# Combining batch 2 of a mixture-of-experts layer with diagonal matrices on TensorE, with new engine orders

**Profile.** One profiled execution on the slowest core, in us unless ns is written; L12 is line 12 of the kernel. 1 busy time (PEld: TensorE's weight loads), 2 busy tenths in 40 slices (PEclk: granted clock), 3 DMA queues, 4 the chain that ended last, 5 costly groups with the idle time before them and its releaser, 6 DMA issues.

```text
span 119.3 us, 2427 instructions
## 1 busy us (share of the span) xinstructions
PE 105.0 (88%) x812; PEld 80.6 (68%) x812; DVE 83.8 (70%) x230; ACT 75.8 (64%) x189; POOL 55.3 (46%) x117
## 2 busy tenths in 40 slices
PE   0399999997959999999989977999989999989970
PEld 0143544432636666978978956998979999979870
DVE  0049566977499797987699893488965379897840
ACT  4025889950298878859976243799996986233900
POOL 4036092100036636595389898879853000001940
PEclk9999999999999999999999999999999999999999
DMA  2999999992000000000000000000000000000003
GB/s 69 342 419 423 429 405 301 329 306 79 8 0 0 3 0 5 0 3 0 0 5 0 0 5 0 0 0 0 0 8 3 0 0 5 0 0 0 5 5 96
DMA packets 6320, 9.71 MB, mean 81 GB/s; under 512 B 544, under 2 KB 4768, under 8 KB 5792
## 3 DMA queue, kind: packets, MB, share of 16 engines
q1 hardware_dynamic: 5776, 9.25, 22.5%
q10 hardware_dynamic: 528, 0.26, 0.8%
HBM read 9.25 MB, written 0.26 MB: 80 GB/s over the span
## 4 chain that ended last, share of the span: by engine, by line
PE 48%; POOL 18%; DVE 17%; issue 6%; DMA 4%; ACT 3%; SPq 1%; POOLq 0%; DVEq 0%; ACTq 0%
PE score_ps L834 6%; PE score_ps L770 6%; PE score_ps L758 6%; DMA x_sb<-in_x 4%; PE score_ps L930 4%; PE turn_ps L845 4%; PE head_ps L855 3%; PE misc_ps L876 3%; DVE won L1360 3%; DVE work L1363 3%; PE score_ps L826 3%; ACT probs L534 3%; POOL rstd L366 2%; PE score_ps L749 2%; PE turn_ps L948 2%
## 5 line engine op out<-in xcount | busy, mean ns | idle before, releaser
L427 POOL TENSOR_TENSOR probs<-probs,rinv 128x512 f32<-128x512 f32 x16 | 16.7, 1049 | 18.3 <-DVE rinv L1251 18.3
L534 ACT ACTIVATE probs<-score_ps,negmax 128x128 f32<-128x128 f32 x64 | 17.7, 393 | 7.0 <-DVE negmax L1238 6.9
L930 PE MATMUL score_ps<-xfT,w_sb 128*128 128x128 f32 x128 | 17.0, 277 | 0.0
L930 PEld LDWEIGHTS score_ps<-xfT,w_sb 128*128 128x128 f32 x128 | 15.5, 192 | 0.0
L604 ACT ACTIVATE probs<-score_ps 128x512 f32<-128x512 f32 x16 | 9.4, 598 | 8.3 <-PE score_ps L930 8.2
L433 POOL TENSOR_SCALAR ctx_sb<-ident,gate 128x128 f32<-128x128 f32 x8 | 4.7, 609 | 19.1 <-DVE gate L1440 19.1
L749 PE MATMUL score_ps<-ctxk_sb,wk_sb 128*128 128x512 f32 x16 | 8.8, 698 | 5.3 <-DMA ctxk_sb<-in_ctx_t 5.0
L1238 DVE TENSOR_REDUCE negmax<-score_ps 128x4 f32<-128x512 f32 x16 | 10.6, 677 | 2.6 <-PE score_ps L834 2.5
L1249 DVE TENSOR_REDUCE rsum<-probs 128x4 f32<-128x512 f32 x16 | 10.8, 673 | 0.8 <-ACT probs L534 0.8
L834 PEld LDWEIGHTS score_ps<-kT_sb,qT_sb 64*128 64x128 f32 x128 | 8.1, 187 | 4.2 <-issue 4.2
L834 PE MATMUL score_ps<-kT_sb,qT_sb 64*128 64x128 f32 x128 | 10.6, 293 | 0.0
(11 more groups left out here) (182 smaller groups left out, 218.7 us busy)
## 6 DMA issues: line engine op xcount, KB each, us to landing
ctx_sb<-in_ctx SPq DMA_DIRECT2D x4, 1024.0 KB, 11.6
w_sb<-in_w SPq DMA_DIRECT2D x1, 1024.0 KB, 7.7
wk_sb<-in_w_k SPq DMA_DIRECT2D x2, 256.0 KB, 3.9
wv_sb<-in_w_v SPq DMA_DIRECT2D x1, 512.0 KB, 6.3
wq_sb<-in_w_q SPq DMA_DIRECT2D x1, 512.0 KB, 11.0
wo_sb<-in_w_o SPq DMA_DIRECT2D x1, 512.0 KB, 16.5
ctxk_sb<-in_ctx_t ACTq DMA_DIRECT2D x1, 256.0 KB, 4.2
x_sb<-in_x SPq DMA_DIRECT2D x1, 256.0 KB, 4.8
```

The source lines that it names most:

```text
L427: nc.gpsimd.tensor_tensor(probs[:, i % PB], probs[:, i % PB], rinv[:, i, :].unsqueeze(2).to_broadcast([P, 4, T]), ALU.mult).then_inc(scale ...
L534: a = nc.scalar.activation(probs[:, i % PB, j, :], score_ps[i % 4][:, j * T:(j + 1) * T], ACT.Exp, bias=negmax[:, i, j:j + 1])
L930: mm = nc.tensor.matmul(score_ps[k % 2][:, (2 * e2 + f) * T:(2 * e2 + f + 1) * T], w1_sb[:, 2 * ep + e2, f * P:(f + 1) * P], xfT[:, b, :], ...
```

**Timings so far.**

- time, median of 3 runs: 121.71 us (lowest 120.84)
- the profiled execution's own time: 121.1 us
- its span: 119.3 us, 2427 instructions
- PE busy: 105.0 us, 88%
- DVE busy: 83.8 us, 70%
- ACT busy: 75.8 us, 64%
- POOL busy: 55.3 us, 46%
- chain that ended last, by engine: PE 48%, POOL 18%, DVE 17%, issue 6%, DMA 4%, ACT 3%

**Computes.**

```python
x = x + xattn(layernorm(x), ctx, ctx)     # 16 heads of 64, causal mask of -10000
x = x + attn(layernorm(x))                # exp, sigmoid and cumsum along the rows, see the kernel
# mixture of experts: E = 8 experts, T = 512 tokens, cap = T // E = 64
xt = layernorm(x).reshape(T, D)
probs = softmax(xt @ Wg)
_, top_idx = top_k(probs.T, cap)          # each expert takes its 64 best tokens
# a token goes to its best expert among those that took it, else to its best expert
weights = take_along_axis(probs, tok2exp[:, None], axis=1)[:, 0]
for e in range(E):
    gate = where(tok2exp == e, weights, 0.0)
    out = out + gate[:, None] * (gelu(xt @ W1[e]) @ W2[e])
x = x + out
```

**Change tried.** Batch 2 gives all eight answers to `combine` (before: four), so DVE does four fewer `add_answer`, ACT fills four more diagonals and TensorE runs four more combine steps. The copy of batch 2's first four answers out of PSUM (`expert_out(2, 0)`) moves from ACT to DVE, between two rounds of the routing; the second four are copied by ACT. The second `probE` copy moves from DVE to ACT. DVE and not ACT turns five of the 16 attention units (before: three), the banks of small PSUM results are dealt out anew, and the step lists of PE, ACT, DVE and POOL are reordered from the attention to the end.

```diff
-    PE_EXPERTS = (8, 8, 4, 0)
+    PE_EXPERTS = (8, 8, 8, 0)
...
-        TURN_DVE = (2, 10, 14)
+        TURN_DVE = (1, 2, 8, 13, 15)
...
-        rows_ps = (misc_ps, misc_ps, misc_ps, misc_ps)
-        turn2_ps = (misc_ps, misc_ps, head_ps, misc_ps)
-        gate_ps = (misc_ps, misc_ps, head_ps, misc_ps)
-        mix_ps = (misc_ps, head_ps, misc_ps, head_ps)
-        turn3_ps = (misc_ps, head_ps, misc_ps, misc_ps)
-        logit_ps = (misc_ps, head_ps, misc_ps, misc_ps)
-        picked_ps = (head_ps, misc_ps)
+        rows_ps = (misc_ps, misc_ps, misc_ps, head_ps)
+        turn2_ps = (misc_ps, misc_ps, misc_ps, head_ps)
+        gate_ps = (misc_ps, misc_ps, misc_ps, misc_ps)
+        mix_ps = (misc_ps, misc_ps, misc_ps, misc_ps)
+        turn3_ps = (head_ps, head_ps, misc_ps, head_ps)
+        logit_ps = (head_ps, head_ps, misc_ps, head_ps)
+        picked_ps = (misc_ps, misc_ps)
...
# POOL, common
-                norm3(2)
-                post_oar(3)
+                post_oar(3)
+                norm3(2)
                 post_x1b(3)
                 norm3(3)
...
# PE, common, from the third turn of the experts' input on
+                post_proj(3)
+                hidden(6)
                 post_turn3(2)
-                post_proj(3)
+                answer(4)
                 post_logits(2)
-                answer(4)
-                hidden(6)
                 answer(5)
                 post_turn3(3)
+                answer(6)
+                post_logits(3)
                 hidden(7)
                 post_probs(0)
-                post_logits(3)
                 hidden(8)
-                answer(6)
+                post_probs(1)
                 hidden(9)
-                post_probs(1)
                 answer(7)
+                hidden(10)
                 answer(8)
-                hidden(10)
+                hidden(11)
                 answer(9)
-                hidden(11)
+                hidden(12)
                 answer(10)
-                hidden(12)
+                hidden(13)
                 answer(11)
-                hidden(13)
+                hidden(14)
                 answer(12)
-                hidden(14)
-                answer(13)
                 post_picks()
                 hidden(15)
+                answer(13)
                 answer(14)
                 answer(15)
+                combine(1, 0)
+                combine(2, 0)
...
# DVE, common, the end
                 top_round(6)
+                expert_out(2, 0)
                 top_round(7)
                 choose()
                 gates()
-                add_answer(2, 4)
                 add_answer(3, 0)
-                add_answer(2, 5)
                 add_answer(3, 1)
-                add_answer(2, 6)
                 add_answer(3, 2)
-                add_answer(2, 7)
                 add_answer(3, 3)
...
```

More of the change, by code:

```diff
@@ L246, in left @@
             return (proj_act, j // 3 + 1) if j % 3 == 0 else (proj_dve, j - j // 3)
-        TURN_DVE = (2, 10, 14)
+        TURN_DVE = (1, 2, 8, 13, 15)
+        TURN_ACT = (0, 3, 4, 5, 7, 6, 9, 10, 11, 12, 14)
         def turner(i):
-            on_dve = sum(1 for k in range(i + 1) if k in TURN_DVE)
-            return (pt_dve, on_dve) if i in TURN_DVE else (pt_act, i + 1 - on_dve)
+            return (pt_dve, TURN_DVE.index(i) + 1) if i in TURN_DVE else (pt_act, TURN_ACT.index(i) + 1)
         def unit(i):
@@ L448, in common @@
                     scale(11)
+                    scale(12)
                 norm2(0)
                 if attention:
-                    scale(12)
                     scale(13)
+                    scale(14)
                 norm2(1)
                 if attention:
-                    scale(14)
+                    scale(15)
                 gate_products(0)
                 gate_levels(0)
-                if attention:
-                    scale(15)
                 sums_by_gates(0)
+                gate_products(1)
                 shifted_products(0)
-                gate_products(1)
+                gate_levels(1)
                 post_oar(0)
-                gate_levels(1)
+                sums_by_gates(1)
                 post_x1b(0)
-                sums_by_gates(1)
                 shifted_products(1)
@@ L469, in common @@
                 norm3(0)
+                norm2(3)
                 post_oar(1)
+                gate_products(2)
                 post_x1b(1)
-                norm2(3)
-                gate_products(2)
                 gate_levels(2)
+                sums_by_gates(2)
                 norm3(1)
-                sums_by_gates(2)
                 shifted_products(2)
@@ L479, in common @@
                 post_oar(2)
+                gate_levels(3)
                 post_x1b(2)
-                gate_levels(3)
                 sums_by_gates(3)
                 shifted_products(3)
+                post_oar(3)
                 norm3(2)
-                post_oar(3)
                 post_x1b(3)
@@ L637, in common @@
                     exps(4)
-                    turned(1)
                     exps(5)
                     exps(6)
+                    exps(7)
                 heads_out(0)
                 if attention:
-                    exps(7)
                     turned(3)
@@ L647, in common @@
                     turned(4)
+                    exps(10)
                     turned(5)
-                    exps(10)
+                heads_out(1)
+                if attention:
+                    exps(11)
+                    turned(7)
+                    turned(6)
+                    exps(12)
                 heads_out(2)
                 if attention:
[L652 to L655, removed]
                     exps(13)
                 heads_out(3)
-                post_input(0)
                 if attention:
-                    turned(8)
                     turned(9)
@@ L663, in common @@
                     exps(15)
-                heads_out(4)
+                post_input(0)
+                if attention:
+                    turned(10)
+                    turned(11)
                 post_key_gate(0)
                 post_other_gates(0)
-                if attention:
-                    turned(11)
-                post_input(1)
+                heads_out(5)
                 if attention:
                     turned(12)
-                    turned(13)
                 post_key_gate(1)
                 post_other_gates(1)
+                if attention:
+                    turned(14)
                 heads_out(6)
-                if attention:
-                    turned(15)
                 heads_out(7)
                 norm2(2)
-                norm3(0)
-                post_input3(0)
+                post_input(2)
                 post_key_gate(2)
@@ L687, in common @@
                 post_key_gate(3)
+                norm3(1)
+                post_other_gates(3)
                 gelu(2)
-                post_other_gates(3)
-                post_input3(1)
                 gelu(3)
+                gelu(4)
                 post_router(1)
-                gelu(4)
                 gelu(5)
+                post_prob(1)
+                gelu(6)
                 post_router(2)
-                gelu(6)
+                post_router(3)
+                post_prob(2)
                 gelu(7)
-                post_router(3)
+                post_probE(1)
                 gelu(8)
+                gelu(9)
                 expert_out(1, 1)
-                gelu(9)
                 gelu(10)
-                expert_out(2, 0)
                 gelu(11)
@@ L706, in common @@
                 gelu(13)
+                expert_out(2, 1)
                 gelu(14)
                 gelu(15)
+                diagonal(0, 0)
                 diagonal(2, 0)
-                diagonal(0, 0)
+                diagonal(0, 1)
                 diagonal(2, 1)
-                diagonal(0, 1)
+                diagonal(0, 2)
                 diagonal(2, 2)
-                diagonal(0, 2)
+                diagonal(0, 3)
                 diagonal(2, 3)
-                diagonal(0, 3)
                 diagonal(0, 4)
+                diagonal(2, 4)
                 diagonal(0, 5)
+                diagonal(2, 5)
                 diagonal(0, 6)
+                diagonal(2, 6)
                 diagonal(0, 7)
+                diagonal(2, 7)
             masked_keys_vanish = read_flag(act)
@@ L985, in common @@
                     turn_probs(2)
+                    score_set(4, 0)
                 if attention:
@@ L990, in common @@
                 if attention:
-                    score_set(4, 0)
+                    score_set(4, 1)
                     turn_probs(3)
-                    score_set(4, 1)
+                    score_set(5, 0)
                     turn_probs(4)
-                    score_set(5, 0)
-                    turn_probs(5)
+                    score_set(5, 1)
                 if attention:
@@ L1001, in common @@
                 if attention:
```

(166 more changed lines are left out.)

**Effect.** Change in run time: +1.4%.

The kernel after takes 122.89 us (median of 4 runs, 122.36 to 123.35), the kernel before 121.28 us. The ratio is 1.014, with a 95% interval from 1.010 to 1.018: slower by about 1.4%, and so by less than 2%. One of the four executions of the kernel before took 267.09 us and is left out of the ratio.

What follows compares the result with a forecast made beforehand. From the attention on, TensorE was taken to bound the kernel, with DVE's routing chain beside it taking just as long. 1.5 us more behind post_probs(1), less 0.9 and 0.9 before it, made -0.3 us: 121.4 us, between 119.7 and 123.4.

Steps and rivals of the forecast that it cites:

- three terms of the sum: 1.5 us more after post_probs(1), 0.9 us less for one block fewer before it, 0.9 us less for removed waits.
- the gain ahead of the routing: Before post_probs(1) ends: 0.9 us for one block fewer and 0.9 us for waits removed by the new order.
- one block fewer ahead of post_probs(1): On PE ahead of post_probs(1): one hidden block less to run, a gain of 0.9 us.
- waits that the new order can remove: Ahead of post_probs(1): at most two PE waits of 0.7 us each; 0.9 us counted for these and smaller ones.
- PE's two waits of 0.7 us: PE waiting for the third output projection's heads and the first batch's normalised rows; at most these two could be removed.
- the copy of batch 2's answers: Between two routing rounds: costs DVE up to 0.69 us, the departing probE copy returns about 0.2; post_picks wait grows 0.4 us.
- the block that now stands behind the picks: After post_picks: one block more adds 0.9 us, of which some 0.6 us was lost before to diagonals not yet filled.
- What stands behind post_probs(1): From post_probs(1) to the kernel's end: about 1.5 us more, from added combine steps, routing copy and moved block.
- 0.9 + 0.4 + 0.9 - 0.6: After post_probs(1): four combine steps 0.9, longer post_picks wait 0.4, block behind the picks 0.9, less 0.6 already lost.
- PE's wait at the picks: At post_picks, still behind twelve blocks: PE's wait for the routing's selection was to grow by 0.4 us.
- The four gated additions that DVE is spared: On DVE near the end: hidden behind PE, so sparing them gives nothing.
- The other side: Gates and recurrence's output products share one bank; four waits of some 0.7 us give 124.3 us; slower by over 2%: 0.11.

**Why the prediction had the direction wrong, though the time lay in its range.**

The forecast was 121.4 us, no change that matters with a small gain, between 119.7 and 123.4 us. Measured were 122.89 us, a loss of 1.4% (ratio 1.010 to 1.018). That the time still lies in the range is owed to the range's width; of the three terms of the sum, 1.5 - 0.9 - 0.9 = -0.3 us, one did not come at all.

**The main cause** of the loss is the work that the change adds at the end of TensorE's list: four more products with diagonals, and the waiting for diagonals that are not yet filled. Where PE was kept busy in the middle with products that nobody reads, so that its clock stayed full, the new order took 1.0151 times the kernel before with the added steps, and 1.0003 times (0.997 to 1.0035) with four of batch 2's answers given back to DVE. In the old order, too, all eight diagonals gave 1.016. The traces show 1.13 us of it: the closing run of combine steps took 4.48 us with 20 steps and 5.61 us with 24, of which 4 x 0.223 = 0.89 us are PE's own pace and 0.24 us waits for the last diagonals of batch 2. The timed ratios ask for 1.5%, some 1.8 us; their intervals leave at least 0.8%, about 1 us, so the two agree within the noise. Of the rest above 1.13 us, 0.32 us in the two profiled executions stand ahead of the attention, where the lists are the same; what is left was not traced to a step.

The whole account, from the start of the copy of the queries (the last step ahead of the attention) to the end of the last combine step, in four profiled executions whose clock was full until then:

| stretch, us | before | new order, batch 2 half by DVE | the same, PE kept busy | new order, all eight diagonals, PE kept busy |
|---|---|---|---|---|
| to the end of post_probs(1), the second step that hands probabilities to the routing | 67.06 | 66.52 | 66.50 | 66.50 |
| to post_picks, where PE takes the routing's selection | 11.51 | 11.87 | 11.87 | 11.87 |
| to the first combine step | 3.40 | 4.09 | 4.08 | 4.08 |
| the combine steps | 4.93 | 4.48 | 4.48 | 5.61 |
| sum | 86.90 | 86.96 | 86.93 | 88.06 |

**The step that failed is the gain ahead of the routing.** The forecast counted 0.9 us for one block fewer ahead of post_probs(1), and 0.9 us for waits that the new order can remove, 1.8 us in all. The traces show 67.06 - 66.50 = 0.56 us: less than the one block of 0.89 us, so the second 0.9 us did not come, and some 0.3 us of the first went too. PE's two waits of 0.7 us were removed, and in their place it waited, in the kernel after, 1.2 us for batch 2's normalised rows, 0.5 us for their turned copy and 0.5 us for the first expert input. The 1.2 us hang on POOL, which makes the factors for those rows in a list that has hardly a break there (busy for 7.05 of the 8 us from 68 to 76). When these factors were put three products earlier in that list, the wait fell from 1.2 to 0.3 us, another of 0.6 us came, and the ratio was 1.015. The two waits of 0.5 us stayed in that run, so they hang on something else: they are round trips from PE over a copy on ACT or DVE and back, with nothing between them in PE's new list. No run put another step between them. The error was to take a wait that a new order may remove for a wait that is removed: the work that PE waited for had not become less, and steps that depend on each other now stood side by side.

**The 0.56 us that were won were not kept.** Without the added steps the new order lost as much again behind post_probs(1): 0.36 us on the way to the picks, for the copy of batch 2's answers on DVE, and 0.68 us for the block that now stands behind the picks, less 0.45 us in the combine steps, whose diagonals had more time to be filled. So it came to the time of the old order: 86.93 us for 86.90, and a ratio of 1.0003.

**What stands behind post_probs(1): forecast +1.5 us, measured +1.71 us** in the profiled execution of the kernel after. (The forecast's own terms, 0.9 + 0.4 + 0.9 - 0.6, come to 1.6 us.) The way to the picks grew from 11.51 to 11.85 us; 0.4 us had been forecast for the copy of batch 2's answers, which took 0.52 us between two routing rounds. PE's wait at the picks itself did not grow (0.5 us before, 0.4 us after), since PE came later too: it waited 0.50 us for a gelu behind a table load on ACT, which the forecast did not have. With the copy on ACT instead, the ratio fell from 1.014 to 1.009 (intervals that overlap), and the wait at the picks was gone. The way from the picks to the first combine step grew by 0.69 us, the combine steps by 0.68 us. This half of the sum was sound.

**The four gated additions that DVE is spared give nothing.** That was forecast, and nothing in the runs speaks against it: with them back on DVE and the combine steps out, the kernel was faster, not slower. No run moved the additions alone.

**The other side came another way than feared.** The forecast's way to a slower kernel was a shared PSUM bank, with four waits of 0.7 us for its reader and 124.3 us. No such row is among PE's waits in the kernel after.

**The clock was missing from the forecast.** In the profiled execution of the kernel after, PE was busy for 1.91 of the 4 us from 72 to 76 us, and its granted clock then was 0.50 for some 3 us; the first hidden block took 1.60 us for 0.99. It is no main cause: the three other runs had mean clocks of 0.994 to 0.997, and with the clock held full the kernel was no faster (122.84 us). But where the mean clock was low, single runs took about 1.1 us more, and the profiled execution, at 123.35 us, is the slowest of the four.

**What to carry to other kernels.**

Moving work from an engine that has time to one that closes the kernel costs its full price at that engine's pace, here 0.22 us a step, and also the waits for what feeds it: count what the feeders can fill in that stretch (here ACT fills one diagonal in 0.29 us, POOL one in 0.59 us) against what the closing engine takes. For a new order of lists, count a wait as won only if the work behind it gets less or comes from an engine with time to spare; a move within a full list shifted the wait here. Look also for steps that the new order puts side by side though one needs the other's result. And judge a reordering apart from the work that it comes with: here the order was worth nothing (1.0003, from 0.997 to 1.0035), and with the added work the ratio was 1.015.

**What the runs showed of the hardware that had not been expected.**

Behind a stretch in which TensorE was busy about half of the time, its granted clock fell to the lower level, without any single wait over 1.2 us; by the mean clocks it did so in some executions of the same kernel and not in others. The profiled executions, PE busy from 72 to 76 us and the mean granted clock from 76 to 84 us:

| kernel | PE busy of 4 us | granted clock after |
|---|---|---|
| before | 3.27 us | 1.00 |
| all eight in the old order | 3.26 us | 1.00 |
| after | 1.91 us | 0.79 |
| after, copy on ACT | 1.91 us | 0.79 |
| after, normalisation earlier | 2.17 us | 0.79 |
| after, batch 2 half by DVE | 2.23 us | 1.00 |
| after, PE kept busy | 3.95 us | 1.00 |

For the kernel with batch 2 half by DVE the profiled execution shows a full clock there, and four of its six runs had a mean clock of 0.986 and took about 1.1 us more. With PE kept busy by products that nobody reads, all 14 runs of two kernels had a mean clock of 0.995 or more. The Trainium skill says in "TensorE: Matmul & The Clock Gate", Part 1, that the throttled state is the default and that activity releases it; the rows agree in that the clock fell only behind stretches where PE did little, and do not show what the default is: every span begins at 1.00, with PE still waiting for its input. That nine idle products, which add work to the engine that sets the pace, cost no time that could be measured (1.0151 for 1.0141), and that for the kernel without the added steps they went with a ratio of 1.0003 for 1.0117, was not expected.
